# A macaron layer on one core: dense steps moved into steps without PV, and a gate's first sum split off

## The chip, the cores and the metric

One NeuronCore of a Trainium2 chip runs the whole program. The metric is the device time of one execution in microseconds; less is better. TensorE is PE below, VectorE DVE, ScalarE ACT, GpSimd POOL and SyncE SP. Each engine works through a queue of its own, in order, and waits on semaphores for the others.

## The reference

Input x has 16 batches of 512 rows with 128 channels, in fp32. Three residual blocks follow each other:

```python
x = x + 0.5 * ffn(layernorm(x), w_gate, w_up, w_down)      # hidden 384, weights int * 1/127
x = x + attn(layernorm(x), qkv_w, qkv_b, proj_w, proj_b)   # 16 heads of 8, rotary q and k
x = x + 0.5 * ffn(layernorm(x), w_gate, w_up, w_down)

ffn:  (silu(x @ w_gate.T) * (x @ w_up.T)) @ w_down.T
attn: softmax(q @ k.T / sqrt(8)) @ v, then @ proj_w.T + proj_b
```

## The kernel before

**Attention sets the beat.** A batch has 64 score tiles (16 heads, four row blocks of 128 keys). Each tile is made twice: once as max scores for the row maximum (`max`, a matmul at L752 and a reduce on DVE at L590) and once as exp scores (`exp`, a matmul at L740 and an exponential on ACT at L506). Both matmuls use 32 rows of the array, four heads in four strips. `pv` (L768) multiplies the probabilities of four tiles with the values, eight matmul passes into one PSUM bank. Scores for the maximum run 42 tiles ahead of the exponentials (`LEAD`).

**One plan for all engines.** `WHEN` (L42) gives each piece of work a step relative to its batch's first exp tile; a batch is 32 steps (`STEPS`) of two exp tiles and two max tiles. `plan()` (L77) lays all 16 batches out on one axis, batch b shifted by 32 b, so the steps of several batches lie side by side. Within a step come exp, max, then what is due half a step earlier, exp, max, then what is due on the step itself, with pv first. pv stands in even steps. Each engine walks through this one list and does its own share, so the list is each queue's order. `SECOND` (L69) delays some of batch 1's pieces. With n the step within a batch, FFN2's `down2` of batch b at 55, for example, runs in step 23 of batch b + 1, and FFN1's `gate1` at -69 in step 27 of batch b - 3.

**The pieces.** FFN: `xT` transposes the normalized rows, ACT copies them, `split` makes a high and a low part on POOL, and `gate` and `up` (L784 to L794) are three sums each (high x high, high x low, low x high) of 128x512. ACT takes tanh of the gate (L558), DVE makes `silu` from it and the gate's bank (L626), and `hid` from silu and the up's bank (L633). `down` (L795) has twelve matmuls for each half, read by `ffn` on DVE. Attention: `kT`, `qT` (L774), `v` (L804), rotary work on POOL, `place` DMAs on SP. At the end `oCopy` copies the PV bank to `oT` on ACT (L548), `oT` transposes it on PE (L771), `oDiv` divides by the sums on DVE (L606), twice for each batch; then `attnT`, `proj` and `attnAdd` (L663).

**The two dense banks.** All dense work shares two PSUM banks in turn (`N_DENSE`). PE waits before each use until the use two places back has been read:

```python
if st in USE:
    k = bank(st)
    wait(pe, dense_read[k], USE[st] // N_DENSE)
```

The gate's bank is read last by `silu`, the up's by `hid`. The exp scores have two banks, so exp tile n waits until ACT has done tile n - 2; the max scores have three. After the last max tile, exp tiles use all five.

Of the kernel before, what the change touches and what calls it, by code (L numbers as in the profile page):

```python
# [36 lines left out]
N_RES = 4  # L37
# [13 lines left out]
    ("ropeK", 0, -50), ("ropeK", 1, -49), ("ropeK", 2, -48), ("kSplit", 0, -47),  # L51
    ("ropeQ", 0, -46), ("ropeQ", 1, -45), ("ropeQ", 2, -44), ("qSplit", 0, -43),
    ("place", 0, -32), ("vAug", 0, -31), ("place", 1, -28), ("place", 2, -23), ("place", 3, -16),
# [2 lines left out]
    ("oCopy", 0, 16), ("oT", 0, 22), ("oDiv", 0, 22.5),
    ("oCopy", 1, 32), ("oT", 1, 34), ("oDiv", 1, 34.5),
# [794 lines left out]
```

## Time and profile before

| | us |
|---|---|
| median of 3 runs | 1105.01 |
| lowest, highest | 1101.49, 1106.08 |
| the profiled execution | 1105.23 |
| its span, first to last instruction | 1101.8 |
| first exp matmul begins | 101.9 |
| busy: PE, DVE, ACT, POOL | 1016.0, 891.2, 697.0, 488.1 |
| mean granted clock of TensorE | 0.964 of 2.4 GHz |

The profile has one record for each instruction: its start, its length, its engine and line, what it wrote and read, and, where the engine was idle before it, what released it. Matmuls are pipelined and their spans overlap, so that the distance from one start to the next says more than a length. The pieces of the plan can be found in it by line and by tile name.

### The profile page before, as it was taken

The page shows a single profiled execution, that of the slowest core. Times are in us where ns is not written, and L with a number is a line of the kernel's source. Part 1 is how long each engine was busy: PE and PEld are TensorE (multiplying, and loading weights), DVE is VectorE, ACT ScalarE, POOL GpSimd, SP SyncE. Part 2 cuts the span into 40 slices and gives each one's busy share as a digit, 9 for nine tenths or more (in the row PEclk, how much of TensorE's full clock was granted, in tenths as well). Part 3 has the DMA queues.
Part 4 walks back from the last instruction along what each step waited for, and adds up shares of the span by engine and source line. Part 5 has one row for each costly group of instructions (what it writes and reads, how often), then busy time and mean ns, then how long its engine had stood idle before and what let it go on. Part 6 is the DMA issues. An engine that isn't in the chain of part 4 may idle for free. (4 is left out here: it accounts for less than half of the span.)

```text
span 1101.8 us, 18552 instructions
## 1 busy us (share of the span) xinstructions
PE 1016.0 (92%) x6343; PEld 485.0 (44%) x6343; DVE 891.2 (81%) x1870; ACT 697.0 (63%) x1305; POOL 488.1 (44%) x591
## 2 busy tenths in 40 slices
PE   7578989999999999999999999999999999899886
PEld 5334334444444444444444454444444444334334
DVE  4567888898988888898988888898988888878623
ACT  2102767676676767676676768676676767666761
POOL 6443546356281826355371817365372706220200
PEclk9767999999999999999999999999999999979998
DMA  2211112021212112021212112020212111110000
GB/s 59 62 48 41 52 30 70 13 57 44 57 36 56 46 34 68 14 65 35 57 36 57 46 38 64 20 69 26 56 36 57 36 44 48 34 39 12 2 10 10
DMA packets 32733, 46.39 MB, mean 42 GB/s; under 512 B 9409, under 2 KB 11073, under 8 KB 32641
## 3 DMA queue, kind: packets, MB, share of 16 engines
q1 hardware_dynamic: 31200, 44.27, 14.0%
q10 hardware_dynamic: 1440, 0.95, 0.3%
q8 instruction: 50, 0.82, 0.3%
q14 instruction: 43, 0.34, 0.1%
HBM read 5.21 MB, written 4.19 MB: 9 GB/s over the span
## 5 line engine op out<-in xcount | busy, mean ns | idle before, releaser
L590 DVE TENSOR_REDUCE neg_max<-max_ps 128x1 f32<-128x512 f32 x1024 | 666.8, 682 | 127.5 <-PE max_ps L752 124.4
L506 ACT ACTIVATE probs<-exp_ps 128x512 f32<-128x512 f32 x1000 | 543.1, 596 | 201.9 <-PE exp_ps L740 200.9
L752 PE MATMUL max_ps<-k_op,q_op 32*128 32x512 f32 x1024 | 334.3, 507 | 9.0 <-DVE neg_max L590 8.1
L740 PE MATMUL exp_ps<-q_op,k_op 32*128 32x512 f32 x1000 | 318.4, 499 | 14.6 <-ACT probs L506 14.5
L768 PE MATMUL pv_ps<-probs,v_aug 128*32 128x512 f32 x2048 | 276.3, 612 | 4.6 <-ACT probs L506 4.6
L740 PEld LDWEIGHTS exp_ps<-q_op,k_op 32*128 32x128 f32 x1000 | 128.2, 182 | 270.5 <-ACT probs L506 201.3
L752 PEld LDWEIGHTS max_ps<-k_op,q_op 32*128 32x128 f32 x1024 | 134.4, 185 | 28.0 <-DVE neg_max L590 23.9
L472 POOL TENSOR_TENSOR v_aug<-v_rows,b_v 128x128 f32<-128x128 f32 x64 | 27.2, 460 | 247.6 <-PE pv_ps L768 247.6
L446 POOL TENSOR_SCALAR var_eps<-mean_var 128x4 f32<-128x4 f32 x48 | 11.4, 238 | 281.9 <-DVE mean_var L654 281.9
L800 PE MATMUL dense_ps<-w_downT,hid 128*128 128x128 f32 x768 | 101.9, 283 | 6.4 <-DVE hid L633 4.8
L558 ACT ACTIVATE tanh<-dense_ps 128x512 f32<-128x512 f32 x96 | 57.4, 598 | 68.6 <-PE dense_ps L793 65.5
L800 PEld LDWEIGHTS dense_ps<-w_downT,hid 128*128 128x128 f32 x768 | 90.6, 192 | 22.4 <-issue 16.6
L626 DVE SCALAR_TENSOR_TENSOR silu<-tanh,dense_ps 128x512 f32<-128x512 f32 x96 | 65.1, 678 | 22.0 <-ACT tanh L558 22.0
L768 PEld LDWEIGHTS pv_ps<-probs,v_aug 128*32 128x32 f32 x2048 | 40.4, 108 | 67.9 <-issue 57.7
L633 DVE TENSOR_TENSOR hid<-silu,dense_ps 128x512 f32<-128x512 f32 x96 | 65.0, 677 | 1.3
L448 POOL TENSOR_TENSOR rstd<-var_eps,minus_half 128x4 f32<-128x4 f32 x48 | 50.3, 1048 | 4.0
L307 POOL TENSOR_SCALAR x_hat<-x_in,mean_var,rstd 128x128 f32<-128x128 f32 x60 | 48.2, 817 | 0.4 <-issue 0.4
L307 POOL TENSOR_SCALAR x_hat<-x_ffn,mean_var,rstd 128x128 f32<-128x128 f32 x60 | 46.9, 795 | 3.0 <-issue 3.0
L307 POOL TENSOR_SCALAR x_hat<-x_attn,mean_var,rstd 128x128 f32<-128x128 f32 x60 | 46.9, 795 | 3.0 <-issue 2.8
L778 PE MATMUL dense_ps<-xT,w_qkvT 128*128 128x512 f32 x64 | 37.7, 676 | 5.4 <-ACT xT L529 5.4
L793 PE MATMUL dense_ps<-1_hi,w_gate_hi 128*128 128x512 f32 x48 | 25.1, 522 | 16.0 <-DVE silu L626 13.5
L699 PE MATMUL dense_ps<-ident,x_hat 128*128 128x128 f32 x192 | 32.6, 294 | 4.7 <-DVE x_hat L307 4.0
(135 smaller groups left out, 1108.1 us busy)
## 6 DMA issues: line engine op xcount, KB each, us to landing
q_op<-q_hi SPq DMA_DIRECT2D x128, 64.0 KB
k_op<-k_hi SPq DMA_DIRECT2D x120, 64.0 KB
x_in<-L_attn_x SPq DMA_DIRECT2D x16, 256.0 KB, 2.7
k_swapped<-k_plain SPq DMA_DIRECT2D x32, 128.0 KB, 2.0
q_swapped<-q_plain SPq DMA_DIRECT2D x32, 128.0 KB, 2.0
q_op<-q_lo SPq DMA_DIRECT2D x64, 64.0 KB
out<-y_out SPq DMA_DIRECT2D x16, 256.0 KB, 2.0
k_op<-k_lo SPq DMA_DIRECT2D x60, 64.0 KB
```

The lines of the kernel that those rows point to most:

```text
L307: ins = ns.tensor_scalar(x_hat[n][:, t, :], src[:, t, :], mean_var[n][:, t, 0:1], rstd[n][:, t:t + 1], ALU.subtract, ALU.mult)
L448: nc.gpsimd.tensor_tensor(rstd[n][:], var_eps[n][:], minus_half[:], ALU.pow).then_inc(rstd_ready[n], 1)
L506: nc.scalar.activation(probs[:, t, hs, :], exp_bank(n)[:], ACT.Exp).then_inc(exp_done, 1)
L558: nc.scalar.activation(tanh[:, x, :], dense_ps[bank(st)][:], ACT.Tanh, scale=0.5).then_inc(tanh_ready, 1)
L590: nc.vector.tensor_reduce(neg_max[x // PAIR_TILES][:, t, 4 * half + hs:4 * half + hs + 1], max_ps[m % N_MAX][:], AX_X, ALU.max, negate=Tru ...
L626: nc.vector.scalar_tensor_tensor(silu[n % 2][:], tanh[:, x, :], 1.0, dense_ps[k][:], ALU.add, ALU.mult).then_inc(dense_read[k], 1)
L633: nc.vector.tensor_tensor(hid[:, x, :], silu[n % 2][:], dense_ps[k][:], ALU.mult).then_inc(dense_read[k], 1)
L740: nc.tensor.matmul(exp_bank(n)[:], operand["k"][b % 2][head_strip(hs), g, tile(t)], operand["q"][b % 2][head_strip(hs), g, :], start=True, ...
L752: nc.tensor.matmul(max_ps[m % N_MAX][:], operand["q"][b % 2][head_strip(hs), g, tile(t)], operand["k"][b % 2][head_strip(hs), g, :], start ...
L768: ins = nc.tensor.matmul(pv_ps[head_strip(hs), :], v_aug[b % 2][:, t, g, hs, :], probs[:, t, hs, :], start=(x % 8 == 0), stop=(x % 8 == 7))
L778: nc.tensor.matmul(dense_ps[k][:], w_qkvT[:, at:at + C], xT_2[:], start=True, stop=True).then_inc(dense_ready, 1)
L800: ins = nc.tensor.matmul(dense_ps[k][:, tile(x)], hid[:, j, tile(x)], w_downT[:, j, :], start=(j == 0), stop=(j == J - 1))
```

## The change

Six parts, all in the plan and its bookkeeping; the arithmetic stays.

1. All dense pieces of a batch now stand in odd steps, that is without a pv, but for `maxT` and the new `gateTop`. Pairs share a step: both `oT`, `attnT` with another batch's `xT2`, `kT` with `qT`, `xT3` with another batch's `xT1`.
2. The first of a gate's three sums becomes a piece of its own, `gateTop`, in the even step ahead, behind the pv. It takes the bank, and waits for it; `gate` does the other two sums.
3. `down2` goes from steps 55 and 57 to 65 and 79. For the last two batches `SOONER` puts it back to 55 and 57, and `oT` 0 and `oDiv` 0 to 22 and 22.5.
4. `oT` 0 goes from 22 to 35 and `oT` 1 from 34 to 35; `oDiv` 0 to 35.5 and `oDiv` 1 from 34.5 to 36. `attnT` stays at 37.
5. Two buffers each for `hid` (one for each FFN), `x_attn` and `oT`.
6. POOL's and SP's pieces move along (`norm1`, `rope`, `vAug`, `swapK`, `swapQ`, `store`); `SECOND` is 10 and no longer holds `vAug`.

Written out, the dense work of one batch in mid-run stands like this, b being the batch whose exps run (an even step that isn't listed has its PV alone):

```
step   before                          after
 1     down1[b+2] first half           down2[b-2] first half
 2     PV, oT[b-1] 1                   PV
 3     down1[b+2] second half          oT[b-1] 0, oT[b-1] 1
 5     attnT[b-1]                      attnT[b-1], xT2[b+2]
 7     proj[b-1]                       proj[b-1]
 9     xT1[b+3]                        kT[b+2], qT[b+2]
10     PV, xT2[b+2]                    PV
11     kT[b+2]                         v[b+2]
12     PV, maxT                        PV, maxT
13     xT3[b-1], qT[b+2]               xT3[b-1], xT1[b+3]
15     v[b+2]                          down2[b-2] second half
16     PV                              PV, gateTop2[b-1] 0
17     gate2, up2 [b-1] 0              gate2, up2 [b-1] 0
18     PV                              PV, gateTop2[b-1] 1
19     gate2, up2 [b-1] 1              gate2, up2 [b-1] 1
20     PV, gate2[b-1] 2                PV, gateTop2[b-1] 2
21     up2[b-1] 2                      gate2, up2 [b-1] 2
22     PV, oT[b] 0                     PV, gateTop1[b+3] 0
23     down2[b-1] first half           gate1, up1 [b+3] 0
24     PV                              PV, gateTop1[b+3] 1
25     down2[b-1] second half          gate1, up1 [b+3] 1
26     PV                              PV, gateTop1[b+3] 2
27     gate1, up1 [b+3] 0              gate1, up1 [b+3] 2
28     PV, maxT                        PV, maxT
29     gate1, up1 [b+3] 1              down1[b+3] first half
30     PV, gate1[b+3] 2                PV
31     up1[b+3] 2                      down1[b+3] second half
```

The diff, cut to its core:

```diff
-    ("load", 0, -118), ("stats1", 0, -115), ("stats1", 1, -114), ("aggr1", 0, -113), ("norm1", 0, -105),
-    ("xT1", 0, -87), ("split1", 0, -87),
-    ("gate1", 0, -69), ("up1", 0, -69), ("silu1", 0, -68.5), ("hid1", 0, -68),
-    ("gate1", 1, -67), ("up1", 1, -67), ("silu1", 1, -66.5), ("hid1", 1, -66),
-    ("gate1", 2, -66), ("up1", 2, -65), ("silu1", 2, -65), ("hid1", 2, -64.5),
-    ("down1", 0, -63), ("down1", 1, -63), ("ffn1", 0, -62.5), ("down1", 2, -61), ("down1", 3, -61), ("ffn1", 1, -60.5),
...
+    ("load", 0, -118), ("stats1", 0, -115), ("stats1", 1, -114), ("aggr1", 0, -113), ("norm1", 0, -101),
+    ("xT1", 0, -83), ("split1", 0, -83),
+    ("gateTop1", 0, -74), ("gate1", 0, -73), ("up1", 0, -73), ("silu1", 0, -72.5), ("hid1", 0, -72),
+    ("gateTop1", 1, -72), ("gate1", 1, -71), ("up1", 1, -71), ("silu1", 1, -70.5), ("hid1", 1, -70),
+    ("gateTop1", 2, -70), ("gate1", 2, -69), ("up1", 2, -69), ("silu1", 2, -68.5), ("hid1", 2, -68),
+    ("down1", 0, -67), ("down1", 1, -67), ("ffn1", 0, -66.5), ("down1", 2, -65), ("down1", 3, -65), ("ffn1", 1, -64.5),
+    ("stats2", 0, -66), ("stats2", 1, -64), ("aggr2", 0, -63.5), ("norm2", 0, -63), ("res", 0, -60),
+    ("xT2", 0, -59), ("kT", 0, -55), ("qT", 0, -55), ("swapK", 0, -54), ("swapQ", 0, -53), ("v", 0, -53),
...
-    ("oCopy", 0, 16), ("oT", 0, 22), ("oDiv", 0, 22.5),
-    ("oCopy", 1, 32), ("oT", 1, 34), ("oDiv", 1, 34.5),
+    ("oCopy", 0, 16), ("oCopy", 1, 32), ("oT", 0, 35), ("oDiv", 0, 35.5), ("oT", 1, 35), ("oDiv", 1, 36),
...
+    ("gateTop2", 0, 48), ("gate2", 0, 49), ("up2", 0, 49), ("silu2", 0, 49.5), ("hid2", 0, 50),
+    ("gateTop2", 1, 50), ("gate2", 1, 51), ("up2", 1, 51), ("silu2", 1, 51.5), ("hid2", 1, 52),
+    ("gateTop2", 2, 52), ("gate2", 2, 53), ("up2", 2, 53), ("silu2", 2, 53.5), ("hid2", 2, 54),
+    ("down2", 0, 65), ("down2", 1, 65), ("ffn2", 0, 65.5), ("down2", 2, 79), ("down2", 3, 79), ("ffn2", 1, 79.5), ("store", 0, 80),
...
+SOONER = {("oT", 0): -13, ("oDiv", 0): -13, ("down2", 0): -10, ("down2", 1): -10, ("ffn2", 0): -10,
+          ("down2", 2): -22, ("down2", 3): -22, ("ffn2", 1): -22, ("store", 0): -22}
...
+            if b >= B - 2:
+                late += SOONER.get((what, x), 0)
...
-        if what in DENSE_USERS and not (what.startswith("down") and x % 2):
+        if what.startswith("gateTop"):
+            use["gate" + what[-1], b, x] = len(use)
+        elif what in DENSE_USERS and not what.startswith("gate") and not (what.startswith("down") and x % 2):
             use[st] = len(use)
...
-        x_attn = sb("x_attn", [P, T, C])
+        x_attn = [sb(f"x_attn{k}", [P, T, C]) for k in range(2)]
...
-        hid = sb("hid", [P, J, L])
+        hid = {n: sb(f"hid{n}", [P, J, L]) for n in "12"}
...
-        oT = sb("oT", [P, L])
+        oT = [sb(f"oT{k}", [P, L]) for k in range(2)]
...
-                    if b >= 1:
-                        wait_read(dve, ("down2", b - 1, 0))
-                        wait_read(dve, ("down2", b - 1, 2))
+                    if b >= 2:
+                        wait_read(dve, ("down2", b - 2, 0))
+                        wait_read(dve, ("down2", b - 2, 2))
...
+                elif what.startswith("gateTop"):
...
+                    if x == 0:
+                        pe.wait_ge(split_ready[n], b + 1)
+                    wait(pe, dense_read[k], USE[st] // N_DENSE)
+                    nc.tensor.matmul(dense_ps[k][:], w_hi["gate"][:, tile(x)], hi[n][:], start=True, stop=False)
                 elif what.startswith(("gate", "up")):
...
                     for m, (a, c) in enumerate(((w_hi, hi), (w_hi, lo), (w_lo, hi))):
-                        ins = nc.tensor.matmul(dense_ps[k][:], a[w][:, tile(x)], c[n][:], start=(m == 0), stop=(m == 2))
+                        if w == "up" or m > 0:
+                            ins = nc.tensor.matmul(dense_ps[k][:], a[w][:, tile(x)], c[n][:], start=(m == 0), stop=(m == 2))
```

## Rows read from the trace of the kernel before

**Rows 1.** The page: busy us (share) xcount; then slices of the span in tenths.
```profile
PE 1016.0 (92%) x6343; PEld 485.0 (44%) x6343; DVE 891.2 (81%) x1870; ACT 697.0 (63%) x1305; POOL 488.1 (44%) x591
...
PE   7578989999999999999999999999999999899886
```

**Rows 2.** Stretches: from:to, length, busy us (xcount) of PE, PEld, DVE, ACT, POOL, clock, DMA.
```profile
0.00:101.90 101.90, 70.74 (x247) 43.33 (x247) 59.15 (x136) 16.92 (x30) 53.93 (x73) 0.75 0.19 53
...
590.70:652.30 61.60, 59.74 (x393) 28.35 (x393) 54.31 (x116) 43.11 (x82) 31.10 (x37) 1.00 0.16 46
```

**Rows 3.** Timeline of PE, steps 17 to 19 of batch 8: start, length in us, engine, line.
```profile
621.22 0.49 PE L740 MATMUL exp_ps<-q_op,k_op 32*128 32x512 f32 x1
...
621.95 0.50 PE L793 MATMUL dense_ps<-3_hi,w_gate_hi 128*128 128x512 f32 x1
...
623.54 0.49 PE L740 MATMUL exp_ps<-q_op,k_op 32*128 32x512 f32 x1
...
623.98 1.06 PE L768 MATMUL pv_ps<-probs,v_aug 128*32 128x512 f32 x8
...
624.98 0.50 PE L740 MATMUL exp_ps<-q_op,k_op 32*128 32x512 f32 x1
```

**Rows 4.** Timeline of PE, steps 20 and 21 of batch 8.
```profile
627.54 0.50 PE L740 MATMUL exp_ps<-q_op,k_op 32*128 32x512 f32 x1
...
629.45 0.50 PE L793 MATMUL dense_ps<-3_hi,w_gate_hi 128*128 128x512 f32 x1 [0.41 <-DVE silu L626]
...
630.34 0.49 PE L740 MATMUL exp_ps<-q_op,k_op 32*128 32x512 f32 x1
```

**Rows 5.** Timeline of PE, steps 7, 12, 13 and 25 of batch 8.
```profile
604.14 1.16 PE L815 MATMUL dense_ps<-w_projT,attnT 128*128 128x128 f32 x8
...
605.23 0.50 PE L740 MATMUL exp_ps<-q_op,k_op 32*128 32x512 f32 x1
...
614.02 0.60 PE L758 MATMUL dense_ps<-ident,max_parts 128*16 128x128 f32 x4
...
614.55 0.50 PE L740 MATMUL exp_ps<-q_op,k_op 32*128 32x512 f32 x1
...
614.99 0.65 PE L699 MATMUL dense_ps<-ident,x_hat 128*128 128x128 f32 x4
...
615.48 1.02 PE L778 MATMUL dense_ps<-xT,w_qkvT 128*128 128x512 f32 x2
...
616.44 0.49 PE L740 MATMUL exp_ps<-q_op,k_op 32*128 32x512 f32 x1
...
638.22 1.60 PE L800 MATMUL dense_ps<-w_downT,hid 128*128 128x128 f32 x12
...
639.75 0.50 PE L740 MATMUL exp_ps<-q_op,k_op 32*128 32x512 f32 x1
```

**Rows 6.** Timeline of ACT, step 18 of batch 8.
```profile
624.13 1.08 ACT L506 ACTIVATE probs<-exp_ps 128x512 f32<-128x512 f32 x2 [0.58 <-PE exp_ps L740]
```

**Rows 7.** Timeline of DVE, step 20 of batch 8.
```profile
628.11 0.69 DVE L590 TENSOR_REDUCE neg_max<-max_ps 128x1 f32<-128x512 f32 x1 [0.33 <-PE max_ps L752]
...
628.72 0.68 DVE L626 SCALAR_TENSOR_TENSOR silu<-tanh,dense_ps 128x512 f32<-128x512 f32 x1
```

**Rows 8.** Timeline of DVE, step 3 of batch 8.
```profile
597.84 0.35 DVE L614 RECIPROCAL recip<-dense_ps 128x32 f32<-128x32 f32 x1
...
598.22 0.49 DVE L619 TENSOR_TENSOR attn<-dense_ps,recip 128x128 f32<-128x128 f32 x2
...
598.62 0.68 DVE L590 TENSOR_REDUCE neg_max<-max_ps 128x1 f32<-128x512 f32 x1
```

**Rows 9.** Timeline of PE, steps 29 to 31 of batch 13: quads' first rows.
```profile
953.16 0.49 PE L740 MATMUL exp_ps<-q_op,k_op 32*128 32x512 f32 x1
...
956.28 0.49 PE L740 MATMUL exp_ps<-q_op,k_op 32*128 32x512 f32 x1
```

**Rows 10.** Stretches again: a part of batch 14's steps.
```profile
979.20:992.70 13.50, 12.73 (x54) 5.27 (x50) 6.85 (x11) 7.74 (x14) 3.16 (x4) 0.50 0.13 33
```

More of the change, by code:

```diff
@@ L42 @@
 WHEN = [
[8 rows of a table removed]
[L51 to L53 removed]
[8 rows of a table added]
+    ("ropeK", 0, -49), ("ropeK", 1, -48), ("ropeK", 2, -47), ("kSplit", 0, -46),
+    ("ropeQ", 0, -45), ("ropeQ", 1, -45), ("ropeQ", 2, -44), ("qSplit", 0, -43),
+    ("place", 0, -32), ("vAug", 0, -26), ("place", 1, -28), ("place", 2, -23), ("place", 3, -16),
     ("neg", 0, -6), ("maxT", 0, -4), ("rows", 0, -4),
     ("neg", 1, 10), ("maxT", 1, 12), ("rows", 1, 12),
[L56 to L57 removed]
+    ("oCopy", 0, 16), ("oCopy", 1, 32), ("oT", 0, 35), ("oDiv", 0, 35.5), ("oT", 1, 35), ("oDiv", 1, 36),
     ("attnT", 0, 37), ("proj", 0, 39), ("attnAdd", 0, 39.5),
@@ L60 @@
     ("xT3", 0, 45), ("split3", 0, 45),
[4 rows of a table removed]
[4 rows of a table added]
 ] + [("pv", 4 * g + t, 8 * g + 2 * t + 2) for g in range(GROUPS) for t in range(T)]
-SECOND = {"xT2": 9, "kT": 9, "swapK": 9, "qT": 9, "swapQ": 9, "v": 9, "ropeK": 9, "kSplit": 9, "ropeQ": 9, "qSplit": 9,
-          "vAug": 9, "place": 5}
+SECOND = {"xT2": 10, "kT": 10, "swapK": 10, "qT": 10, "swapQ": 10, "v": 10, "ropeK": 10, "kSplit": 10, "ropeQ": 10, "qSplit": 10,
+          "place": 5}
+SOONER = {("oT", 0): -13, ("oDiv", 0): -13, ("down2", 0): -10, ("down2", 1): -10, ("ffn2", 0): -10,
+          ("down2", 2): -22, ("down2", 3): -22, ("ffn2", 1): -22, ("store", 0): -22}
 ON_DVE = {("norm1", 0), ("split1", 0), ("norm2", 0), ("ropeK", 0), ("kSplit", 0), ("ropeQ", 0), ("qSplit", 0),
@@ L99 @@
 PLAN = plan()
-WARM = {("gate1", 0, 0): 2, ("xT2", 0, 0): 3, ("xT3", B - 1, 0): 6, ("gate2", B - 1, 0): 2}
+WARM = {("gateTop1", 0, 0): 2, ("xT2", 0, 0): 3, ("xT3", B - 1, 0): 6, ("gateTop2", B - 1, 0): 2}
 DENSE_USERS = ("maxT", "oT", "xT1", "xT2", "xT3", "kT", "qT", "attnT", "proj", "down1", "down2", "v",
@@ L117, in number_uses @@
             done[(what, b, x - 1) if what.startswith("down") else st] = len(done)
-        if what.startswith("gate"):
+        if what in ("gate1", "gate2"):
             gate[st] = len(gate)
@@ L300, in normalize @@
             n = int(what[-1]) - 1
-            src = (x_in[b % 2], x_ffn1, x_attn)[n]
+            src = (x_in[b % 2], x_ffn1, x_attn[b % 2])[n]
             if b >= 1:
@@ L549, in run @@
                     act.wait_ge(pv_done, 16 * b + 8 * (x + 1))
-                    if (b, x) != (0, 0):
-                        wait_dense(act, ("oT", b, 0) if x else ("oT", b - 1, 1))
-                    nc.scalar.copy(oT[:], pv_ps[:]).then_inc(o_copied, 1)
-                elif what.startswith("gate"):
+                    if b >= 1:
+                        wait_dense(act, ("oT", b - 1, x))
+                    nc.scalar.copy(oT[x][:], pv_ps[:]).then_inc(o_copied, 1)
+                elif what in ("gate1", "gate2"):
                     wait_dense(act, st)
@@ L632, in run @@
                     wait_read(dve, g_st)
-                    nc.vector.tensor_tensor(hid[:, x, :], silu[n % 2][:], dense_ps[k][:],
+                    nc.vector.tensor_tensor(hid[what[-1]][:, x, :], silu[n % 2][:], dense_ps[k][:],
                                             ALU.mult).then_inc(dense_read[k], 1)
@@ L636, in run @@
                     n = int(what[-1]) - 1
-                    src = (x_in[b % 2], x_ffn1, x_attn)[n]
+                    src = (x_in[b % 2], x_ffn1, x_attn[b % 2])[n]
                     if not x:
@@ L676, in run @@
                     wait(dve, stored, 16 * b)
-                    nc.vector.tensor_tensor(halves(y_out, x), dense_ps[k][:, half_cols(x)], halves(x_attn, x),
+                    nc.vector.tensor_tensor(halves(y_out, x), dense_ps[k][:, half_cols(x)], halves(x_attn[b % 2], x),
                                             ALU.add).then_inc(dense_read[k], 1)
@@ L724, in run @@
                     k = bank(st)
-                    wait(pe, dense_read[k], USE[st] // N_DENSE)
+                    if what not in ("gate1", "gate2"):
+                        wait(pe, dense_read[k], USE[st] // N_DENSE)
                 if what == "exp":
@@ L772, in run @@
                     pe.wait_ge(o_copied, 2 * b + x + 1)
-                    transposes(st, lambda t: oT[:, tile(t)])
+                    transposes(st, lambda t: oT[x][:, tile(t)])
                 elif what in ("kT", "qT"):
@@ L783, in run @@
                     transposes(st, lambda t: x_hat[n][:, t, :])
+                elif what.startswith("gateTop"):
+                    n = {"1": "1", "2": "3"}[what[-1]]
+                    st = ("gate" + what[-1], b, x)
+                    k = bank(st)
+                    if (what, b, x) == ("gateTop1", 0, 0):
+                        pe.wait_ge(weights_ready, 6)
+                        pe.wait_ge(weights_lo, 2)
+                    if x == 0:
+                        pe.wait_ge(split_ready[n], b + 1)
+                    wait(pe, dense_read[k], USE[st] // N_DENSE)
+                    nc.tensor.matmul(dense_ps[k][:], w_hi["gate"][:, tile(x)], hi[n][:], start=True, stop=False)
                 elif what.startswith(("gate", "up")):
@@ L799, in run @@
                     for j in range(J):
-                        ins = nc.tensor.matmul(dense_ps[k][:, tile(x)], hid[:, j, tile(x)], w_downT[:, j, :],
+                        ins = nc.tensor.matmul(dense_ps[k][:, tile(x)], hid[what[-1]][:, j, tile(x)], w_downT[:, j, :],
                                                start=(j == 0), stop=(j == J - 1))
```

7 lines of the change are left out of this document (1 added, 6 removed), and 6 rows, old and new, of the table WHEN.

## The prediction

> **What bounds the kernel now.** I read the page's busy shares first, then the stretches of time, then TensorE's instructions in order over one batch. TensorE (PE) is busy 92% of the span and at 9 tenths or more in most slices, VectorE (DVE) 81%, ScalarE (ACT) 63% [rows 1]. One batch in mid-run takes 61.6 us and PE is busy 59.7 of them at full clock [rows 2]. So the order of PE's queue is what counts. A batch is 32 steps. Each step has a quad (two exp-score and two max-score matmuls); the even steps then have a PV of eight matmuls, and the dense work of other batches stands between. I call the time from one start to the next start its price, since matmul spans overlap.
>
> Prices at full clock: a quad behind dense work 0.43 or 0.44 (623.54 to 623.98), PV 1.00 (623.98 to 624.98), six gate/up sums in a row 1.59 (621.95 to 623.54) [rows 3]; three sums in a row 0.89 (629.45 to 630.34) [rows 4]. Hence 0.23 for each sum and 0.19 to 0.20 for entering and leaving a group. A half of a down projection 1.53, four transposes 0.49 when more dense work follows (0.59 alone), a second qkv sum 0.96, proj 1.09, maxT 0.53 [rows 5]. Direct behind a PV a quad costs 0.73, not 0.43 (621.22 to 621.95) [rows 3]: ACT begins a pair of exps 0.59 after its matmuls and needs 1.08 for both [rows 6], so the fourth matmul's bank comes free only 1.7 after the quad in front began, and PV covers just 1.43.
>
> The old batch without any wait: quads 32 x 0.43 = 13.8, PV 16.0, down 4 x 1.53 = 6.1, gates and ups 4 x 1.59 + 4 x 0.89 = 9.9, six transposes 3.4, kT and qT 2.0, v and proj 2.2 (v has proj's form), two maxT 1.1. Sum 54.5; the other 7.1 are waits.
>
> **What the change does to one batch in mid-run.** (Batch n here is the stretch in which batch n's exps run.) After it, dense work stands in each odd step; the even ones have only maxT (12 and 28) and the six gateTops (16, 18, 20, 22, 24, 26).
> *Prices.* Old: four of six gates were one group of six with their up, two were split 3 + 3. New: all six are split 1 + 5, which is 6 x (1.59 + 0.20) = 10.7 against 9.9, +0.8. Two oT's, attnT with xT2, kT with qT and xT3 with xT1 now share a group, against one shared group (xT3 with qT) before: -0.3. New sum without waits 55.0. That split has its price in the rows: two entries and exits more. The Trainium skill names a cause, in TensorEngine Tiling (Array Packing), section Key Properties: a change of tiling mode, not merely of tile, drains the TensorE. A full-array sum put between a PV and a quad is such a change twice over. [...]
> *The wait behind PV.* gateTop x needs the bank of gate x-1, which is free when silu x-1 has read it. On DVE that silu stands behind the first max of the same even step. It starts 1.18 after the quad (627.54; silu 628.72), lasts 0.68, and the gate that already stands there today starts 1.91 after the quad (629.45), with 0.41 of idle PE [rows 4, 7]. PV ends at 1.43. So a gateTop behind PV waits 0.47, and so does everything queued behind it on PE: the next quad, hence ACT's exps and DVE's maxes. The quad that could have run meanwhile no longer can. gateTop 0 at 16 waits for nothing; those of 18, 20, 22, 24, 26 do: 5 x 0.47 = 2.35, plus the same for maxT at 28 (it has this wait today). Each gateTop does spare the 0.30 of the quad behind PV. One even/odd pair: 1.43 + 0.47 + 0.42 + 0.43 + 1.36 = 4.11; a pair with six sums in a row today is 1.43 + 0.73 + 1.59 = 3.75 unless it waits for hid, and the pair around the 3 + 3 split is 1.43 + 0.48 + 0.89 + 0.43 + 0.89 = 4.12. DVE is not the bound there (six operations of 0.60 in 4.11).
> *Waits for hid.* down at 29 comes 0.2 before hid 2 is ready; neg at 26 delays one hid, 0.15. Together 0.35.
> *The attention chain.* oDiv 1 moves behind oDiv 0, to the end of step 4 on DVE, and attnT stays in step 5. From the quad of step 4: max 0.57 to 1.17 [rows 4, 7], oDiv 0 0.78 (597.84 to 598.62), max 0.60, oDiv 1 until its last product ends (0.87, 597.84 to 598.71) [rows 8]: 3.41, with the semaphore 3.47. PE wants attnT at 1.43 + 0.73 = 2.16. A new wait of 1.3; queued behind it are xT2, the quad of step 6 and all later ones. DVE and ACT catch up in it, so the steps 6 to 12 then have hardly a wait.
> *Others.* Quads direct behind a PV: 31, 1, 3, 5, 7, 9, 11, 15, 8 x 0.30 = 2.4. Two ACT copies ahead of an exp pair instead of one (steps 5, 9, 13) delay the next quad's banks by 0.1, 0.15 and 0.4: 0.65.
> *Sum.* Waits 2.35 + 0.47 + 0.35 + 1.3 + 2.4 + 0.65 = 7.5, with 55.0 gives **62.5 to 62.6**, about 1.0 more than today's 61.6. Bounds: each wait may be 0.1 off either way over ten places, so 61.6 to 63.6. GpSimd's chain (split 1 later, vAug later, norm1 later) ends some 15 us before its users. On SP, store now stands ahead of place 3 and waits for ffn2; kSplit then waits some 3 us on GpSimd, inside that slack. The doubled hid, x_attn and oT let down2 move 10 and 22 steps later; I cost that at nothing, since it only fills other odd steps. Without that cover a down half costs its 0.6 (below).
>
> **Lead-in, first and last batches.** The eleven batches that have everything (2 to 12) give 11 x 1.0 = +11.0. In the lead-in (101.9 us, granted clock 0.75 [rows 2]) batch 2's down1 now stands ahead of the first exp: two halves at 1.53 (full clock) to 3.1 (half), plus the splits, less one empty wait: +0.6 to +7.8, taken as +4. In exchange batch 0 loses them. A pair of steps with nothing dense costs 3.12 (953.16 to 956.28 [rows 9]), one with a down half 3.7, so a half in an empty pair costs 0.6 and moving it away gives 0.6: batch 0's 1.2. Batch 13 loses down1 and down2 halves, -0.6. Batch 14 takes two down halves and the 1.3 wait less what empty steps give, +1.1; batch 15 two halves and part of the wait, +1.8. The tail behind the last exp has the same chain in the same order, 0. Sum: 11.0 + 4 - 1.2 - 0.6 + 1.1 + 1.8 = +16.1. The profiled execution had a span of 1101.8 and a time of 1105.2, the median is 1105.0: **1121.3 us**.
>
> **Rivals.**
> A, faster. The gateTops don't wait: silu is ready when PV ends. Then 5 x 0.47 leaves each of some 13 batches, 30 us, time 1091. It decides at silu ending under 1.43 after the quad; in the rows it ends at 1.86 [rows 4, 7], because the max ahead of it waits for that same quad. A smaller case with the same sign is a DVE that reaches the silu ahead. 12%.
> B, no change. The 1.3 at attnT only takes the place of waits that DVE's backlog would bring anyway in steps 6 to 10, and more of them than I took off: then a batch is back at 61.3 to 61.6 and the ends remain, 1102 to 1109, say 1107. 14%.
> C, much slower: the clock. Between 979.2 and 992.7 PE was granted half clock (1.2 GHz) behind a stretch with few dense steps, and ran 54 matmuls, where mid-run has 86 in as long; 13.5 x (1 - 54/86) = 5.0 us [rows 2, 10]. The change leaves batch 13 without down2 in steps 22 to 31, so the thin stretch is longer; a second fall, with the lead-in at its upper end, gives 1121 + 5 + 4 to 7 = 1130 to 1133. 13%. The Trainium skill (TensorE: Matmul & The Clock Gate, What's actually happening) says that the throttled state is the default and activity releases it; the trace agrees in the fall behind the thin stretch.
> D, my forecast, 1111 to 1129, likeliest 1121.3: 61%.
>
> **How the numbers follow.** Half a per cent (5.5 us) is about what a measurement of this kernel can tell from no change. Slower by more: D but for its lowest edge, and C, 72%; within: B, 14%; faster: A and the low edge of B, 14%. The range 1102 to 1133 leaves out A and what is above C.
>
> **What would show it.** In the changed profile: an even/odd pair of steps with a gate of 4.1, with 0.4 of idle before the first gate sum at the silu's line in five of six places; attnT's transposes 3.4 to 3.6 behind the quad of step 4, released by DVE's attn; a mid-run batch of 62.5; the first exp 0.6 to 8 us later than 101.9; one fall of the clock near the end of batch 13 or in 14. I am wrong if a mid-run batch is under 61.6, above all if the silu waits are there and the wait at attnT is not, or if the lead-in shortens.

## The result, and the profile after it

The changed kernel takes 1133.11 us (median of 4 runs, 1126.03 to 1133.8), the kernel before, run beside it, 1104.82 (4 runs). The ratio is 1.0246, with an interval of 1.020 to 1.0293. So it is slower, as forecast, but by 28 us where I had said 16. 1133.1 stands at the very top of my range of 1102 to 1133. It is above the 1111 to 1129 that I gave my own account (D), and lies where rival C had put it. Of the ratios further down, e3's leaves out two of its four runs, which took over 1.5% longer than its fastest.

The page of the kernel after, to be read against [rows 1]: span, busy time of each engine, PE's slices and the granted clock's.

```profile
span 1132.0 us, 18551 instructions
...
PE 1009.6 (89%) x6343; PEld 480.9 (42%) x6343; DVE 890.2 (79%) x1870; ACT 695.9 (61%) x1305; POOL 489.8 (43%) x591
...
PE   6578989999999989999899989999999999898886
...
PEclk8865699999999999999999999999999999999998
```

No engine has more to do than before: the same number of instructions, DVE 890 against 891 us, PE 6 us less. All 30 us of the longer span are waiting, or work at half clock. The costliest groups of the page give a first hint where PE waits (busy and mean ns, then idle time before them and its releaser):

```profile
L802 PE MATMUL dense_ps<-1_hi,w_gate_hi 128*128 128x512 f32 x48 | 25.7, 536 | 29.7 <-DVE silu L633 26.9
...
L802 PE MATMUL dense_ps<-3_hi,w_gate_hi 128*128 128x512 f32 x48 | 23.9, 497 | 13.3 <-DVE silu L633 12.7
```

L802 is the new `gateTop`: 96 of them waited 43.0 us, and 39.6 of that ended with DVE's silu.

**The ledger.** I cut both profiled executions at the first exp matmul of each batch:

| stretch | before, us | after, us | difference | forecast |
|---|---|---|---|---|
| up to the first exp | 101.9 | 113.7 | +11.8 | +4 |
| batch 0 | 57.4 | 63.9 | +6.5 | -1.2 |
| batch 1 | 61.7 | 61.3 | -0.4 | 0 |
| batches 2 to 12 | 677.9 | 694.7 | +16.8 | +11.0 |
| batch 13 | 58.7 | 57.4 | -1.3 | -0.6 |
| batch 14 | 61.2 | 57.0 | -4.3 | +1.1 |
| batch 15 to its last exp | 51.0 | 51.9 | +0.9 | +1.8 |
| behind it | 32.0 | 32.3 | +0.3 | 0 |

The stretches of the kernel after (from:to, length, busy us and count of PE, PEld, DVE, ACT, POOL, granted clock, DMA), which answer to [rows 2]:

```profile
0.00:113.70 113.70, 78.75 (x275) 49.63 (x275) 60.24 (x141) 16.89 (x30) 54.83 (x73) 0.70 0.17 49
65.80:113.60 47.80, 37.34 (x96) 20.45 (x95) 28.34 (x55) 4.91 (x8) 21.39 (x25) 0.50 0.12 38
113.70:177.60 63.90, 57.13 (x323) 21.66 (x322) 47.19 (x92) 40.30 (x75) 24.89 (x29) 0.84 0.11 32
618.00:680.80 62.80, 58.60 (x397) 27.82 (x396) 54.44 (x116) 43.04 (x81) 31.19 (x37) 1.00 0.16 45
376.50:379.90 3.40, 3.40 (x17) 1.37 (x10) 2.17 (x4) 2.09 (x5) 0.00 (x0) 0.50 0.09 24
```

An undisturbed mid-run batch (the fourth row) takes 62.8 us at full clock, with 58.6 of PE busy: 1.2 more than the old one's 61.6, where I had forecast 1.0. Eleven times 1.2 is 13. Of the rest of the +16.8, 3.5 is in three batches of 63.9 to 64.0, each with one fall of the clock to half for 3.4 us (the fifth row is one). The second and third rows are the lead-in and batch 0. Between 65.8 and 113.6 PE was granted half clock throughout, and again from 117.0 to 137.5: 68.3 us, where the kernel before had 37.6 between 60.9 and 108.7.

**Mid-run, the wait behind PV.** PE's timeline of the kernel after, steps 18 to 20 of batch 8 (start, length, engine, line; idle before and its releaser in brackets), answers to [rows 3, 4]:

```profile
651.37 0.50 PE L747 MATMUL exp_ps<-q_op,k_op 32*128 32x512 f32 x1
...
651.81 1.06 PE L775 MATMUL pv_ps<-probs,v_aug 128*32 128x512 f32 x8
...
653.28 0.49 PE L802 MATMUL dense_ps<-3_hi,w_gate_hi 128*128 128x512 f32 x1 [0.41 <-DVE silu L633]
653.71 0.50 PE L747 MATMUL exp_ps<-q_op,k_op 32*128 32x512 f32 x1
...
655.50 0.49 PE L747 MATMUL exp_ps<-q_op,k_op 32*128 32x512 f32 x1
```

From quad to quad 2.34 and 1.79, together 4.13; forecast 4.11. DVE's timeline of the same step shows the cause:

```profile
651.94 0.69 DVE L597 TENSOR_REDUCE neg_max<-max_ps 128x1 f32<-128x512 f32 x1 [0.50 <-PE max_ps L759]
652.55 0.68 DVE L633 SCALAR_TENSOR_TENSOR silu<-tanh,dense_ps 128x512 f32<-128x512 f32 x1
```

DVE stood idle for 0.50 before a max that needs this very quad (quad at 651.37, max at 651.94), with the silu queued behind that max. The silu begins 1.18 after the quad, as in [rows 4, 7]. Over batches 2 to 12 the steps 18, 20, 22, 24, 26 and 28 have medians of 2.34, 2.33, 2.40, 2.34, 2.34 and 2.44 us.

**Mid-run, the wait at attnT.** PE, steps 4 and 5 of batch 8, then DVE in the same stretch, which answers to [rows 8]:

```profile
624.87 0.50 PE L747 MATMUL exp_ps<-q_op,k_op 32*128 32x512 f32 x1
...
626.30 0.50 PE L747 MATMUL exp_ps<-q_op,k_op 32*128 32x512 f32 x1
...
628.45 0.63 PE L706 MATMUL dense_ps<-ident,attn 128*128 128x128 f32 x4 [1.36 <-DVE attn L626]
...
629.44 0.49 PE L747 MATMUL exp_ps<-q_op,k_op 32*128 32x512 f32 x1
```

```profile
625.44 0.69 DVE L597 TENSOR_REDUCE neg_max<-max_ps 128x1 f32<-128x512 f32 x1 [0.37 <-PE max_ps L759]
626.05 0.35 DVE L621 RECIPROCAL recip<-dense_ps 128x32 f32<-128x32 f32 x1
...
626.83 0.68 DVE L597 TENSOR_REDUCE neg_max<-max_ps 128x1 f32<-128x512 f32 x1
...
627.81 0.49 DVE L626 TENSOR_TENSOR attn<-dense_ps,recip 128x128 f32<-128x128 f32 x2
```

attnT comes 3.58 behind the quad of step 4 (forecast 3.4 to 3.6), with 1.36 of idle PE. Step 5 takes 3.14 us, 1.32 before: the wait, and the transposes of xT2, which now stand there (0.47).

**Lead-in.** SP's queue after, which issues DMAs in the plan's order; then the same load in the kernel before:

```profile
37.72 1.18 SPq L399 DMA_DIRECT2D k_swapped<-k_plain  x2
38.94 0.58 SPq L381 DMA_DIRECT2D x_in<-L_attn_x  x1
```

```profile
33.04 0.35 SPq L374 DMA_DIRECT2D x_in<-L_attn_x  x1
```

Batch 2's `load` (-118, that is -54 in the axis of batch 0) used to stand ahead of batch 0's `swapK`; the change moved `swapK` to -54 too, and ahead of it. `swapK` waits until ACT has written `k_plain`, so the load goes out 5.9 us later. DVE's queue then shows what that costs, and PE's what came behind the first max scores:

```profile
42.35 0.87 DVE L654 BATCH_NORM_STATS2 stats<-x_in 128x6 f32<-128x128 f32 x4 [8.87 <-DMA x_in<-L_attn_x]
```

```profile
60.39 0.51 PE L759 MATMUL max_ps<-k_op,q_op 32*128 32x512 f32 x3
...
105.66 2.93 PE L815 MATMUL dense_ps<-w_downT,hid 128*128 128x128 f32 x12
...
110.81 2.93 PE L815 MATMUL dense_ps<-w_downT,hid 128*128 128x128 f32 x12
...
113.67 0.50 PE L747 MATMUL exp_ps<-q_op,k_op 32*128 32x512 f32 x1
```

DVE stands 8.87 us with the rest of batch 0's rotary work behind it. The first max matmul begins at 60.39 instead of 56.99. Batch 2's two down halves take 2.86 each (105.66 to 108.52, 110.81 to 113.67), the half-clock price, directly ahead of the first exp. The wait behind PV has a counterpart in the lead-in: two gateTops and the maxT there wait 1.38 each for a silu, at half clock. One of them:

```profile
97.94 0.80 PE L802 MATMUL dense_ps<-1_hi,w_gate_hi 128*128 128x512 f32 x1 [1.38 <-DVE silu L633]
```

### The profile page after: what moved, and what is told of

It reads as the page before. It is cut to its first block and busy times, and to the rows that moved or that the text cites. A ratio compares the mean times of both kernels' runs of the same rounds, so it can differ in the third digit from the quotient of the medians.

```text
span 1132.0 us, 18551 instructions
## 1 busy us (share of the span) xinstructions
PE 1009.6 (89%) x6343; PEld 480.9 (42%) x6343; DVE 890.2 (79%) x1870; ACT 695.9 (61%) x1305; POOL 489.8 (43%) x591
## 5 line engine op out<-in xcount | busy, mean ns | idle before, releaser
L759 PE MATMUL max_ps<-k_op,q_op 32*128 32x512 f32 x1024 | 319.5, 511 | 8.4 <-DVE neg_max L597 8.0
L747 PE MATMUL exp_ps<-q_op,k_op 32*128 32x512 f32 x1000 | 307.1, 501 | 14.4 <-ACT probs L513 14.1
L747 PEld LDWEIGHTS exp_ps<-q_op,k_op 32*128 32x128 f32 x1000 | 122.0, 183 | 253.0 <-ACT probs L513 184.5
L453 POOL TENSOR_SCALAR var_eps<-mean_var 128x4 f32<-128x4 f32 x48 | 11.5, 239 | 488.0 <-DVE mean_var L661 487.8
L759 PEld LDWEIGHTS max_ps<-k_op,q_op 32*128 32x128 f32 x1024 | 127.1, 186 | 20.7 <-DVE neg_max L597 15.1
L815 PEld LDWEIGHTS dense_ps<-w_downT,hid 128*128 128x128 f32 x768 | 92.7, 196 | 24.0 <-issue 11.5
L775 PEld LDWEIGHTS pv_ps<-probs,v_aug 128*32 128x32 f32 x2048 | 40.5, 108 | 67.2 <-issue 61.6
L802 PE MATMUL dense_ps<-1_hi,w_gate_hi 128*128 128x512 f32 x48 | 25.7, 536 | 29.7 <-DVE silu L633 26.9
L802 PEld LDWEIGHTS dense_ps<-1_hi,w_gate_hi 128*128 128x128 f32 x48 | 9.6, 200 | 68.7 <-DVE silu L633 47.6
L802 PE MATMUL dense_ps<-3_hi,w_gate_hi 128*128 128x512 f32 x48 | 23.9, 497 | 13.3 <-DVE silu L633 12.7
```

The lines of the kernel that those rows point to most:

```text
L747: nc.tensor.matmul(exp_bank(n)[:], operand["k"][b % 2][head_strip(hs), g, tile(t)], operand["q"][b % 2][head_strip(hs), g, :], start=True, ...
L759: nc.tensor.matmul(max_ps[m % N_MAX][:], operand["q"][b % 2][head_strip(hs), g, tile(t)], operand["k"][b % 2][head_strip(hs), g, :], start ...
L775: ins = nc.tensor.matmul(pv_ps[head_strip(hs), :], v_aug[b % 2][:, t, g, hs, :], probs[:, t, hs, :], start=(x % 8 == 0), stop=(x % 8 == 7))
L802: nc.tensor.matmul(dense_ps[k][:], w_hi["gate"][:, tile(x)], hi[n][:], start=True, stop=False)
L815: ins = nc.tensor.matmul(dense_ps[k][:, tile(x)], hid[what[-1]][:, j, tile(x)], w_downT[:, j, :], start=(j == 0), stop=(j == J - 1))
```

## The experiments

My theory at this point: four costs, (1) the silu behind a max that needs the quad just started, (2) oDiv 1 in front of attnT, (3) the load behind `swapK`, (4) batch 2's down1 and what follows it, in the lead-in at half clock. The rivals: a wait that another would replace (DVE's own backlog), the split itself as the cost, and the clock as the cause of the lead-in. Ratios are to the kernel before, timed beside each (1103.7 to 1103.8 us), with a 95% interval. "First exp" is the start of batch 0. The executions of one variant spread over 7 to 22 us, and the longer ones have the lower mean clock; in the profiles the half-clock stretches lie mostly in the lead-in and in batches 13 to 15. So I judge each edit by the undisturbed batch and the stretch it touches, and by the total only once the clock is taken out, at the end of this section.

**e1: oDiv 1 off attnT's path.** On the kernel after:

```diff
-    ("oT", 0, 35), ("oDiv", 0, 35.5), ("oT", 1, 35), ("oDiv", 1, 36),
+    ("oT", 0, 33), ("oDiv", 0, 33.5), ("oT", 1, 35), ("oDiv", 1, 35.5),
```

(`SOONER` has -11 instead of -13 for `oT` 0 and `oDiv` 0, so that the last two batches keep their places.)

> The changed kernel with oT 0 at 33, oDiv 0 at 33.5 and oDiv 1 at 35.5, so that attnT no longer stands right behind two oDivs. My theory: the wait at attnT (step 5 takes 3.14 us, with 1.3 of it waiting for oDiv) is a cost of its own. Step 5 falls to 1.8 to 2.0, a mid-run batch from 62.8 to 61.5 to 61.8, and the short falls of the clock in mid-run (three in the changed kernel), which would come from that wait, go with it: 1114 to 1118 us. Rival B of the prediction: the wait only takes the place of waits that DVE's backlog would bring in steps 6 to 10; then the batch stays at 62.5 to 62.8 and the time at 1129 or above.

Measured: ratio 1.0226 (1.0172 to 1.0281), 1127.97 us; a batch 62.36, not 61.5 to 61.8. Step 5 fell from 3.14 to 1.65, but step 4 rose from 1.43 to 2.30, and steps 6 and 7 by 0.19 together. (Step 1 rose by 0.44 and step 3 fell by 0.45: there the transposes of oT 0 only changed places.) DVE in steps 3 to 5 of batch 8 of e1:

```profile
619.11 2.48 DVE L597 TENSOR_REDUCE neg_max<-max_ps 128x1 f32<-128x512 f32 x4
621.50 0.35 DVE L621 RECIPROCAL recip<-dense_ps 128x32 f32<-128x32 f32 x1
621.88 0.49 DVE L626 TENSOR_TENSOR attn<-dense_ps,recip 128x128 f32<-128x128 f32 x2
622.29 1.88 DVE L597 TENSOR_REDUCE neg_max<-max_ps 128x1 f32<-128x512 f32 x3
```

No gap is left in this stretch: four maxes, the division, three maxes. So only 0.44 of the 1.36 comes off; the rest was time that DVE needs anyway. Rival B of the prediction is in part right, at this one wait. The short falls of the clock are gone from batches 2 to 12, as I had expected if they came from that wait (below).

**e2: whole gates.** gateTop in its gate's own step, six sums in a row again, the places of everything else as after:

```diff
-    ("gateTop1", 0, -74), ("gate1", 0, -73), ("up1", 0, -73),
+    ("gateTop1", 0, -73), ("gate1", 0, -73), ("up1", 0, -73),
```

(and so for all six)

> The changed kernel with gateTop in the gate's own step, so that the six sums of gate and up stand in a row again, all in odd steps; nothing else is changed. My theory: the split costs the wait for silu (0.47) and two more entries and exits (0.2), and gives the 0.3 of the quad behind PV; whole gates make the pairs of steps 18 to 27 3.8 to 3.9 us instead of 4.13, a mid-run batch 61.3 to 61.8, the time 1113 to 1120 us. The idea of the change: the sum behind PV covers the quad's wait for ACT; then putting it back costs 6 x 0.3 a batch and the time is 1150 us or more.

Measured: 1.0194 (1.0138 to 1.025), 1126.99 us; a batch 62.3, a pair 1.43 + 2.56 = 3.99 against 4.13, and step 27 3.01; I had expected 61.3 to 61.8 and 3.8 to 3.9. The prediction's sum for such a pair without waits is 3.75, so 0.38 was to be had and 0.14 came: the rest returns as waits in the odd steps for hid, further down the same DVE queue. The split is not the main cost. Its lead-in matters for what follows:

```profile
62.80:106.40 43.60, 31.71 (x104) 17.06 (x103) 30.70 (x59) 5.50 (x9) 23.45 (x27) 0.69 0.12 37
```

The same dense work stands there as in the kernel after. The gates no longer wait for silu, but 2.2 us of waits for hid come in their place. The first exp begins at 106.4, and half clock holds 37.6 us in lead-in and batch 0 instead of 68.3. Together the two take 166.0 against 177.6.

**e3: silu half a step sooner.** Nothing moves on PE; on DVE the silu now stands behind both maxes of the odd step, instead of behind the first max of the even one:

```diff
-    ("silu1", 0, -72.5) ... ("silu2", 0, 49.5)
+    ("silu1", 0, -73)   ... ("silu2", 0, 49)
```

(and so for x = 1 and 2)

> The changed kernel with every silu half a step sooner: on DVE it stands behind both maxes of the odd step, ahead of the first max of the even step. My theory: gateTop waits only because silu stands behind that max. Silu then ends 0.6 to 0.7 after the even quad begins, the wait of 0.47 at steps 18, 20, 22, 24, 26 and 28 goes, the pairs fall to 3.66, a mid-run batch to 60.0 to 60.4, the time to 1098 to 1104 us. Rival: tanh is ready too late or DVE is the bound there, so that the maxes behind the silu come late and the pairs stay above 4.0; time 1128 or more.

Measured: 0.9896 (0.9861 to 0.9931) by the runs of 1091.4 and 1094.2; with the two of 1113.5 (the profiled one, with 34.1 us at half clock in batches 13 and 14) and 1111.2 it is 0.999, so the total alone doesn't place e3 against the kernel before. A batch 60.45, at the upper end of 60.0 to 60.4. Steps 18 to 26 (even) 1.86 instead of 2.34, step 28 1.97 instead of 2.44; of these 2.9 us, 0.6 comes back in the odd steps, most of it in 27 and 29, where PE now waits 0.3 each for hid. PE, then DVE, in steps 18 and 19 of batch 8 of e3:

```profile
630.44 1.07 PE L775 MATMUL pv_ps<-probs,v_aug 128*32 128x512 f32 x8
631.44 0.50 PE L802 MATMUL dense_ps<-3_hi,w_gate_hi 128*128 128x512 f32 x1
631.87 0.50 PE L747 MATMUL exp_ps<-q_op,k_op 32*128 32x512 f32 x1
```

```profile
630.36 0.69 DVE L633 SCALAR_TENSOR_TENSOR silu<-tanh,dense_ps 128x512 f32<-128x512 f32 x1 [0.29 <-ACT tanh L565]
630.97 1.28 DVE L597 TENSOR_REDUCE neg_max<-max_ps 128x1 f32<-128x512 f32 x2
```

The same gateTop has no idle time in front of it. The silu runs in the gap in which DVE used to wait for the quad (0.35 after the quad at 630.01, not 1.18). This is the condition that rival A stated, made true by one edit.

**e4: the load put back ahead of swapK.** `load` at -120 instead of -118.

> The changed kernel with each load two steps sooner, so that batch 2's x_in stands ahead of batch 0's swapK on SP again, as in the kernel before. In the changed kernel DVE waits 8.9 us for it in the lead-in, and the rotary work of batch 0 is queued behind that wait. If that wait is why the first max comes 3.4 us later than before, the first exp comes about 3 us sooner (110.5 instead of 113.7) and the time is 1129 to 1131 us; if the lead-in is set by the clock and by TensorE's work alone, both stay within 1 us.

Measured: first exp 110.06, 3.6 sooner, batch 0 58.4 instead of 63.9. The load is issued at 33.76 again. But the total is 1.0301 (1.0251 to 1.0351; 1.028 by the mean of its four runs), no better than after. The step of the lead-in is as expected. The total does not follow: the profiled execution took 1126.4, the median is 1134.4. The other three had lower mean clocks (0.934 to 0.945 against 0.954), so more half clock, which the end of this section takes out.

**e5: batch 2's down1 out of the lead-in.** down1 to the rotary work of batch 2 four steps later:

```diff
+THIRD = ("down1", "ffn1", "stats2", "aggr2", "norm2", "res", "xT2", "kT", "swapK", "qT", "swapQ", "v",
+         "ropeK", "kSplit", "ropeQ", "qSplit")
...
+            if b == 2 and what in THIRD:
+                late += 4
```

> The changed kernel with batch 2's down1 and all that hangs on it up to qSplit four steps later, so that its two halves stand in steps 1 and 3 again and not ahead of the first exp. My theory: those two halves run at half clock there (2.9 us each) and lie bare; the first exp comes 5 to 6 us sooner (108 instead of 113.7) and batch 0 takes at most 2 us more; the sum of lead-in and batch 0 falls from 177.6 to 172 to 174. Rival: the lead-in's length is the clock's doing, and the clock stays low with even less work, so the sum stays within 2 us.

Measured: 1.0212 (1.0172 to 1.0251), 1125.87 us. The first exp begins at 102.2, batch 0 takes 60.5: together 162.7 against 177.6, 14.9 less, where I expected 3.6 to 5.6. The two stretches of e5:

```profile
0.00:102.20 102.20, 68.10 (x248) 41.96 (x248) 59.39 (x137) 16.83 (x30) 54.37 (x73) 0.79 0.17 49
102.20:162.70 60.50, 55.00 (x347) 24.56 (x346) 49.14 (x97) 40.08 (x75) 24.91 (x29) 0.94 0.15 42
```

In this execution the clock is at half for two stretches of 17.1 us (61.8 and 92.5) instead of 68.3 us in two. That doesn't show that the edit brought the clock back: e2, with both down halves in place, had 37.6. Against e2's 166.0, e5 is 3.3 less. Nor do e4's 3.6 and e5's 11.5 at the first exp add up: e5 has 102.2 with the load still behind `swapK`, and e6, with both edits, 101.8.

**e6: e1, e3, e4 and e5 together.**

> The changed kernel with four edits together: silu half a step sooner, oT 0 at 33 with oDiv 0 at 33.5 and oDiv 1 at 35.5, load two steps sooner, and batch 2's down1 four steps later. If the gains add (mid-run batch 60.4 with silu sooner, 0.45 less with the oDivs apart), a mid-run batch takes 59.9 to 60.0 and the first exp comes at 105 to 108, which makes 1078 to 1088 us, under both kernels. If DVE is the bound once silu is early, the batch stays at 60.4.

Measured: 0.9804 (0.9768 to 0.984), 1081.14 us; a batch 60.0, as expected; first exp 101.8, sooner than the 105 to 108. A mid-run batch of e6, against 62.80 and 58.60 after:

```profile
579.00:639.10 60.10, 59.31 (x398) 27.87 (x396) 54.09 (x116) 42.93 (x81) 31.16 (x37) 1.00 0.16 47
```

With the silu's place mended, e1's edit adds 0.4 a batch (60.45 to 60.01), as in e1.

**e7: is the lead-in's clock the work's doing?** Spare matmuls on the kernel after, six before batch 1's xT2 and three before batch 2's first gateTop1.

> The changed kernel with spare matmuls (their result is overwritten) ahead of batch 1's xT2 (six) and of batch 2's first gateTop (three) in the lead-in, where TensorE is granted half clock from 65.8 to 113.6 us. My theory: the lead-in and batch 0 are long because TensorE has too little to do there and stays at half clock; with the spare matmuls the clock returns to full before the gates, and the first exp comes at 105 to 110 instead of 113.7, though the spare matmuls cost some 6 us themselves. Rival: the half clock has nothing to do with how busy TensorE is; then the first exp comes 5 to 10 us later.

Measured: 1.0321 (1.0289 to 1.0352), 1140.11 us; first exp 117.1, not 105 to 110. The stretch from 62.8 to the first exp, after and then e7:

```profile
62.80:113.70 50.90, 40.13 (x109) 21.81 (x108) 31.05 (x60) 5.50 (x9) 24.19 (x28) 0.53 0.12 35
```

```profile
62.80:117.10 54.30, 42.86 (x123) 23.29 (x122) 30.80 (x60) 5.50 (x9) 24.13 (x28) 0.66 0.12 33
```

The spare matmuls themselves:

```profile
71.41 6.64 PE L712 MATMUL exp_ps<-w_downT,ident 128*128 128x384 f32 x12
...
90.48 3.71 PE L712 MATMUL exp_ps<-w_downT,ident 128*128 128x384 f32 x6
```

The mean clock is 0.66 against 0.53, and the half clock holds 47.8 us instead of 68.3. But e2 had 0.69 and 37.6 us without a spare matmul, so e7 doesn't show that the spare work raised the clock. Nor did it pay: the lead-in and batch 0 together are 177.1 against 177.6. My expectation had priced the spare matmuls at some 6 us; their rows hold PE's queue for 10, mostly at half clock. Whether the lead-in's clock is the work's doing stays open.

**e8: the same edit on the kernel before.** silu 0 and 1 half a step sooner there:

```diff
-    ("silu1", 0, -68.5) ... ("silu1", 1, -66.5) ... ("silu2", 0, 49.5) ... ("silu2", 1, 51.5)
+    ("silu1", 0, -69)   ... ("silu1", 1, -67)   ... ("silu2", 0, 49)   ... ("silu2", 1, 51)
```

> The kernel before the change with silu 0 and silu 1 of both FFNs half a step sooner, behind both maxes of the odd step. It has three waits of 0.47 for silu in a batch (gates at steps 20 and 30, maxT at 28). If the place of silu on DVE is the cause of such waits whatever the gates' split, a mid-run batch falls from 61.6 to 60.2 to 60.6 and the time by 14 to 20 us, to 1085 to 1091. If the early silu only pays where gateTop stands behind PV, nothing changes (1104).

Measured: 0.9812 (0.9782 to 0.9843), 1084.03 us; a batch 59.9, better than the 60.2 to 60.6. Steps 19, 20, 28 and 30 fall from 2.56, 2.80, 2.44 and 2.80 to 2.31, 2.32, 1.97 and 2.33: 1.67 together, nearly all of the 1.71 by which the batch fell. The row of [rows 4] with 0.41 of idle, here without it:

```profile
616.86 0.51 PE L793 MATMUL dense_ps<-3_hi,w_gate_hi 128*128 128x512 f32 x1
```

e8 and e6 can't be told apart: the intervals overlap, and the mid-run batches are 59.9 and 60.0. In mid-run the change under study, with its flaws mended, is worth nothing beyond what one edit gives the kernel before.

**e9: e6 with whole gates.**

> The kernel of the four edits together, with gateTop put back into the gate's own step (six sums in a row). With silu early there is no wait for silu left, so this shows what the split itself gives. My theory: a split pair is 1.86 + 1.80 = 3.66 at best, a whole one 1.43 + 0.73 + 1.58 = 3.74, so whole gates cost 0.1 a pair, a mid-run batch 60.4 to 60.6 against 60.0, and 4 to 8 us in all. If the split's two more entries and exits outweigh the covered 0.30, whole gates are as fast or faster: 60.0 or less.

Measured: 0.9755 (0.9729 to 0.9781), 1075.22 us; a batch 60.0, not 60.4 to 60.6. A pair takes 1.43 + 2.32 = 3.75, against 3.65 to 3.78 with the split. The split's two group changes (0.20) are paid for by the 0.30 of the quad behind PV that it spares; the remaining 0.10 shows in three of the six pairs and goes into waits for hid in the others, most of all in step 27, where the split pair takes 0.29 more. Its total is under e6's, with the same mid-run batch; what differs between the profiled executions lies in batches 13 to 15 (55.7, 55.5 and 51.1 against 61.4, 58.2 and 53.5), where e6 had 44 us at half clock and e9 10. Whether whole gates make that fall rarer or these executions merely drew fewer, I can't say.

**e10: e6 with neg behind hid.** `neg` at -5.5 instead of -6, to take away the 0.29 that the up's sums wait in step 27.

> The kernel of the four edits together, with neg 0 half a step later, behind hid 1 and the next max and no longer ahead of hid. Step 27 takes 2.35 us there, the other gate steps 1.80 to 1.92, and I put that down to neg delaying the hid for which up waits. If so, step 27 falls to 1.9 to 2.0 and a batch by 0.3 to 0.4, to 59.6 to 59.7. If up at step 27 waits for something else, step 27 stays above 2.2.

Measured: 0.9744 (0.9713 to 0.9775), 1074.67 us; a batch 59.9, not 59.6 to 59.7. Step 27 falls from 2.35 to 1.91 as expected, but step 29 rises from 2.32 to 2.64. PE in step 29 of e10:

```profile
631.90 1.58 PE L821 MATMUL dense_ps<-w_downT,hid 128*128 128x128 f32 x12 [0.64 <-DVE hid L646]
```

```profile
629.88 1.28 DVE L603 TENSOR_REDUCE neg_max<-max_ps 128x1 f32<-128x512 f32 x2
631.08 0.68 DVE L646 TENSOR_TENSOR hid<-silu,dense_ps 128x512 f32<-128x512 f32 x1
631.67 1.28 DVE L603 TENSOR_REDUCE neg_max<-max_ps 128x1 f32<-128x512 f32 x2
```

DVE runs back to back there; the wait only moved to the next reader. The gain over e6 in the total is thus not shown to be neg's: only 1.7 us of it lies in batches 2 to 12 (658.7 against 660.5). e9 and e10 are the fastest versions here, 2.5% under the kernel before.

**The totals with the clock taken out.** Each execution has a mean granted clock on record, also those without a profile, and the clock has two levels. So twice the missing share of the clock, times the span, is its time at half clock. Within one kernel, over all 79 executions, a us more at half clock goes with 0.34 us more of time. By that slope I bring each kernel to 76 us at half clock, the usual figure of the kernel before. This is an estimate; after it, the executions of a kernel lie within 3.5 us of their median.

| kernel | median, us | us at half clock, median (range) | estimate at 76 us |
|---|---|---|---|
| before (29 runs) | 1103.8 | 75 (68 to 93) | 1102.7 |
| after | 1133.1 | 111 (92 to 120) | 1119.8 |
| e1 | 1128.0 | 113 (105 to 143) | 1114.7 |
| e2 | 1127.0 | 115 (85 to 120) | 1114.1 |
| e3 | 1102.7 | 115 (85 to 147) | 1088.8 |
| e4 | 1134.4 | 126 (103 to 151) | 1117.4 |
| e5 | 1125.9 | 98 (83 to 120) | 1119.0 |
| e6 | 1081.1 | 91 (69 to 106) | 1077.9 |
| e7 | 1140.1 | 112 (100 to 118) | 1126.9 |
| e8 | 1084.0 | 91 (71 to 102) | 1078.8 |
| e9 | 1075.2 | 70 (69 to 89) | 1076.8 |
| e10 | 1074.7 | 71 (62 to 86) | 1076.5 |

The estimates agree with the batches: e1 gains 5.1 (11 batches of 0.44 are 4.8), e3 31.0 (13 batches of 2.35 are 30.6), e4 2.4, e5 only 0.8. The four together make 39.3, and e6 gains 41.9. e6, e8, e9 and e10 lie within 2.3 us of each other. The change itself costs 17 us at equal clock; the other 12 or so of the 28 go with some 35 us more at half clock.

## Why the prediction was right and wrong

**Right, by the rows of before.** The price of a pair with a gateTop (4.11, measured 4.13), the silu as its cause, attnT's place (3.4 to 3.6, measured 3.58), the mid-run batch (62.5 to 62.6, measured 62.8), the sign. At equal clock the total fits too: +17 by the estimate above, +16 forecast. Small terms are off both ways. Of the 0.65 for ACT's copies, steps 6 and 10 show nothing (1.43), steps 14 and 15 0.45 (1.68 against 1.43, 2.46 against 0.73 + 1.53 = 2.26); step 27, with neg, has 0.33 in place of 0.15.

**Luck: that 1133 is inside my range.** By the ledger the lead-in and batch 0 came out 15.5 above the forecast and mid-run 5.8 above; batches 13 to 15 came out 7.0 below it. The range reached to 1133 for a second fall of the clock near the end (rival C), and in the profiled execution there was none. What I left out is the clock: the sum takes it as hardly changed, and the kernel after has some 35 us more of it at half.

**What I called the condition of rival A was decisive.** The change was slower in mid-run because the silu waited on DVE behind a max of the running quad; e3 turned that off alone, and a batch fell by 2.35. That is 5 x 0.47, but not by the forecast's account: six even steps lost 2.9 together, step 28 among them, and waits for hid took 0.6 back. The rival itself didn't happen in the change as made.

**The wait at attnT was rightly seen, but I charged all of its 1.3 to oDiv 1.** e1 shows that 0.44 of it is that, and 0.9 DVE's own backlog, which comes back in step 4 above all. I had this as rival B and gave it 14% as an all-or-nothing case; it was a partial one.

**Lead-in: the term was mis-sized, +4 for +11.8, and lay outside its own bounds of +0.6 to +7.8.** I listed the dense work that moves ahead of the first exp, but did not follow SP's queue there: batch 2's load behind `swapK`. e4 puts it back and gains 3.6. Nor did I carry the wait for silu into the lead-in, where it is 1.38 long; e3 takes it away, and the first exp comes 2.6 sooner, with the same 68.3 us at half clock in lead-in and batch 0. And I took the middle between full and half clock for the down halves, when they ran at half clock (2.86 each). These shares don't add up to 11.8, since the clock moved with them.

**Batch 0: -1.2 forecast, +6.5 measured.** The step that failed is that I reckoned it at full clock. The clock rose just as it began and fell again at 117.0, for 20.5 us; before, it was at half for 3.4 us there. With 6.8 us, as in e4, batch 0 took 58.4, 1.0 above the kernel before and not 1.2 below; the 3.4 us more at half clock are worth about 1.2 by the slope of 0.34, so little shows of the 1.2 that I had booked for down1 moving away. Lead-in and batch 0 together go with their time at half clock: 177.6 us with 68.3 (after), 168.4 with 51.2 (e4), 166.0 with 37.6 (e2), 162.7 with 34.2 (e5). The Trainium skill (TensorE: Matmul & The Clock Gate, What's actually happening) has the throttled state as the default and activity as what lifts it. e7's 0.66 against 0.53 fits that, but e2 had 0.69 without spare work, so no run here shows it. Why the clock held half for 47.8 us with PE 78% busy (37.34 of 47.80) no run here settles.

**The clock in batch 14: forecast as staying (and rival C as a second fall).** In the profiled execution of after it didn't come ([rows 10] has it before); that and the thinner batch 13 gave back 5.6 (forecast: +0.5), which hid part of the error ahead. It comes and goes: of the other variants, some have 10 to 34 us at half clock in batches 13 and 14, and some none.

**Missed: the three short falls in mid-run, 3.5 together.** They stand in no step of mine.
